# GpSimd takes the log addition and the product with u that VectorE made

### Which function is being tuned?

```python
delta = jax.nn.softplus(dt_r @ W_delta + b_delta)
...
def step(h, inps):
    u_t, dt, B_t, C_t = inps
    dA = jnp.exp(dt[:, :, None] * A)
    h = dA * h + (dt * u_t)[:, :, None] * B_t[:, None, :]
    y = jnp.einsum('bdn,bn->bd', h, C_t) + Dv * u_t
    return (h, y)
```

### Which lines change?

`steps` moves from the program of DVE to that of POOL, with the same waits, the same signals and the same places; it stands behind POOL's own odd drive of the step named, and is otherwise the same two operations.

```diff
--- before.py
+++ after.py
@@ block.vector
-            def steps(i, first, end):
-
-                for m in range(first, end):
-                    yield AT["delta", m, 0] + READ + 5.5
-                    v.wait_ge(dl_l.sem, dl_l.at(i, m + 1))
-                    tt(delta[:, m, :], delta[:, m, :], du[:, m, :], ALU.add).then_inc(dl_r.sem, 1)
-                    v.wait_ge(xc_in.sem, xc_in.at(i))
-                    v.wait_ge(dl_r.sem, dl_r.at(i, m + 1))
-                    tt(du[:, m, :], delta[:, m, :], u_of(m), ALU.mult).then_inc(du_r.sem, 1)
...
-                yield from steps(i, 0, NEAR)
...
-            scan(0, Beside(steps(0, NEAR, NK)), Beside(lead(1, (LOOP, 0))), Beside(shares(2)))
+            scan(0, Beside(lead(1, (LOOP, 0))), Beside(shares(2)))
...
-                scan(i, Beside(tail(i - 1)), Beside(steps(i, NEAR, NK)), Beside(lead(i + 1, (LOOP, i))), Beside(shares(i + 2)))
+                scan(i, Beside(tail(i - 1)), Beside(lead(i + 1, (LOOP, i))), Beside(shares(i + 2)))
...
-            scan(NB - 1, Beside(tail(NB - 2)), Beside(steps(NB - 1, NEAR, NK)))
+            scan(NB - 1, Beside(tail(NB - 2)))
@@ block.gpsimd
+            def steps(i, first, end):
+
+                for m in range(first, end):
+                    yield AT["delta", m, 0] + READ + 5.5
+                    pool.wait_ge(dl_l.sem, dl_l.at(i, m + 1))
+                    pool.tensor_tensor(delta[:, m, :], delta[:, m, :], du[:, m, :], ALU.add).then_inc(dl_r.sem, 1)
+                    pool.wait_ge(xc_in.sem, xc_in.at(i))
+                    pool.wait_ge(dl_r.sem, dl_r.at(i, m + 1))
+                    pool.tensor_tensor(du[:, m, :], delta[:, m, :], u_of(m), ALU.mult).then_inc(du_r.sem, 1)
...
-            go_on([Beside(lead(0, (FIRST, 0)))], END)
-            scan(0, Beside(lead(1, (LOOP, 0))))
+            go_on([Beside(lead(0, (FIRST, 0))), Beside(steps(0, 0, NEAR))], END)
+            scan(0, Beside(steps(0, NEAR, NK)), Beside(lead(1, (LOOP, 0))), Beside(steps(1, 0, NEAR)))
             with pool.Fori(1, NB - 1) as i:
-                scan(i, Beside(lead(i + 1, (LOOP, i))))
-            scan(NB - 1)
+                scan(i, Beside(steps(i, NEAR, NK)), Beside(lead(i + 1, (LOOP, i))), Beside(steps(i + 1, 0, NEAR)))
+            scan(NB - 1, Beside(steps(NB - 1, NEAR, NK)))
```

### Where does the old version spend its time?

How to read it: one execution, slowest core, us unless ns; L and a number is a source line. 1 busy time by engine, 2 the same in 40 slices (tenths; PEclk the granted TensorE clock), 3 DMA queues, 4 the chain that set the end, 5 groups by cost and what they waited for, 6 DMA issues and landing times. The chain is left out here.

```text
span 23572.4 us, 334260 instructions
## 1 busy us (share of the span) xinstructions
PE 19176.7 (81%) x100834; PEld 6983.9 (30%) x100834; DVE 19255.4 (82%) x17938; ACT 15757.3 (67%) x21216; POOL 6342.5 (27%) x3909
## 2 busy tenths in 40 slices
PE   5888888888888888888888888888888888888887
PEld 1323223232232232322322323223323232233232
DVE  5888888888888888888888888888888888888887
ACT  3666667666666676666666766666666666666674
POOL 1222222222222222222222222222222222222222
PEclk8888888888888888888888888888888888898887
DMA  5544555545455455454454555544545455455452
GB/s 149 134 129 131 134 130 133 134 132 132 130 133 131 129 133 134 131 133 129 132 133 129 134 131 133 132 129 131 134 129 133 133 133 133 128 134 133 130 132 75
DMA packets 1418386, 3083.51 MB, mean 131 GB/s; under 512 B 207811, under 2 KB 786695, under 8 KB 1407858
## 3 DMA queue, kind: packets, MB, share of 16 engines
q1 hardware_dynamic: 1372146, 2992.85, 48.1%
q10 hardware_dynamic: 44032, 64.26, 1.0%
HBM read 2796.25 MB, written 221.51 MB: 128 GB/s over the span
## 5 line engine op out<-in xcount | busy, mean ns | idle before, releaser
L1556 POOL TENSOR_TENSOR drive<-du,Bb 128x784 f32<-128x784 f32 x3072 | 5685.1, 1851 | 16370.9 <-DVE drive L1220 16370.9
L586 PE MATMUL state_sum<-state,fold 128*64 128x392 f32 x24576 | 5787.5, 600 | 557.2 <-DVE state L1364 549.1
L1364 DVE TENSOR_TENSOR_SCAN state<-decay_even,drive 128x784 f32<-128x784 f32 x3072 | 5500.4, 1790 | 119.1 <-ACT decay_even L919 1.6
L1364 DVE TENSOR_TENSOR_SCAN state<-decay,drive 128x784 f32<-128x784 f32 x3072 | 5471.5, 1781 | 0.2 <-POOL drive L1556 0.2
L1220 DVE TENSOR_TENSOR prod<-state_sum,Cb 128x784 f32<-128x784 f32 x3072 | 2957.8, 963 | 2958.7 <-PE state_sum L586 2956.4
L919 ACT ACTIVATE decay_even<-delta,alog 128x784 f32<-128x784 f32 x3072 | 2810.8, 915 | 3569.0 <-DVE state L1364 3548.7
L586 PE MATMUL scan_sum<-prod,fold 128*64 128x392 f32 x12288 | 2955.7, 562 | 2040.2 <-DVE prod L1220 2040.0
L586 PE MATMUL bank<-rep,taps 120*32 120x392 f32 x30720 | 3183.3, 536 | 309.1 <-ACT image L919 203.2
L1220 DVE TENSOR_TENSOR drive<-du,Bb 128x784 f32<-128x784 f32 x3072 | 2939.1, 957 | 240.7 <-ACT t L919 144.9
L586 PEld LDWEIGHTS state_sum<-state,fold 128*64 128x64 f32 x24576 | 1747.1, 157 | 3993.5 <-issue 2605.2
L919 ACT ACTIVATE decay<-delta,alog 128x784 f32<-128x784 f32 x3072 | 2883.8, 939 | 0.8
(11 more groups left out here) (169 smaller groups left out, 17473.6 us busy)
## 6 DMA issues: line engine op xcount, KB each, us to landing
Bb<-bc_rows SPq DMA_DIRECT2D x3072, 392.0 KB, 4.3
rep<-expanded_images SPq DMA_DIRECT2D x3840, 168.0 KB
Cb<-bc_rows SPq DMA_DIRECT2D x3072, 196.0 KB, 3.6
expanded_images<-image SPq DMA_DIRECT2D x1152, 112.0 KB, 2.5
rep<-conv_in_images SPq DMA_DIRECT2D x1152, 112.0 KB, 3.8
dwo<-in_pww SPq DMA_DIRECT2D x65, 1152.0 KB, 5.7
conv_in_images<-image SPq DMA_DIRECT2D x384, 112.0 KB, 3.1
xc<-xc ACTq DMA_DIRECT2D x384, 98.0 KB, 2.8
```

The lines of the kernel that those rows point to most:

```text
L586: return pe.matmul(out, lhsT, rhs, start=start, stop=stop)
L1364: v.tensor_tensor_scan(state[:, j % STATES, :], DP[:, 0:L] if j % 2 == 0 else decay[:, j // 2 % DECAYS, :], drive[:, j % 2, :], 0.0, ALU.m ...
L1556: pool.tensor_tensor(drive[:, j % 2, :], du[:, 2 * s + r, :], Bb[:, b % BSLOTS, :], ALU.mult).then_inc(drive_r.sem, 1)
```

### How long did it take before?

| | before |
|---|---|
| median of 3 runs | 23471.11 us (23461.38 to 23479.66) |
| the profiled execution, its own time | 23574.18 us |
| its span | 23572.4 us |
| PE busy | 19176.7 us (81%) |
| DVE busy | 19255.4 us (82%) |
| ACT busy | 15757.3 us (67%) |
| POOL busy | 6342.5 us (27%) |
| mean granted clock of PE | 0.88 |

### What was predicted before the run?

The path was taken to pass between DVE and PE, DVE unbroken except for the product's waits for PE's folded states. Block gains summed to 7.1 us of a sample, 64 x 7.1 = 450 us, giving 23020 us, range 22760 to 23300.

### Faster or slower?

Change in run time: -0.69%.

| | before | after |
|---|---|---|
| median | 23475.39 us (4 runs, 23461.38 to 23502.96) | 23295.28 us (4 runs, 23282.34 to 23395.07) |
| ratio | | 0.9931, 95% interval 0.9902 to 0.996 |
| profiled execution, its own time / its span | 23574.18 / 23572.4 us | 23395.07 / 23393.1 us |
| DVE busy | 19255.4 us | 19200.1 us |
| DVE idle (span less busy) | 4317.0 us | 4193.0 us |

The kernel became 180 us faster, 2.8 us of a sample. The forecast was 450 us, 23020 us with a range from 22760 to 23300. (The two profiled executions are 99 and 100 us slower than the medians.) The odd line of the table is the busy time of DVE: operations worth 739 us were taken off it, and it fell by 55 us.

What follows compares the result with a forecast made beforehand.

Steps and rivals of the forecast that it cites:

- That 739 us come off VectorE: DVE: two operations of 0.949 and 0.975 us leave it, six times for each of 64 samples, 739 us.
- That about 60% of this is won, 450 us, the rest going into waits for TensorE and a late odd drive: Whole kernel: 7.1 of 11.5 us of a sample won; behind block 2 the time goes into the product's wait for PE.
- the gains named for the single blocks: Per sample: 0.7 us for block 0, 1.9 block 1, nothing block 2, 1.5 block 3, 1.3 block 4, 1.7 block 5.
- That the moved operations cost 1.84 us each on GpSimd, in time in which it idles: POOL: priced like its own drive of the same shape, about 3.7 us a block, in pairs where it idles 3 to 9 us.
- That block 0 is held up by a late odd drive, for 1.2 us: Block 0: odd scan could start at 12225.7 but starts near 12226.9, POOL's odd drive ending near 12226.8; about 0.7 us won.
- The way to a slower kernel: POOL takes 3 us or more per operation, delaying odd drive and scan; near 23890 us; slower by over 0.2%: chance 0.07.

### Why was the prediction wrong?

The main cause of the measured outcome: GpSimd's additions and products read SBUF, and while one runs, a VectorE operation with both inputs in SBUF does not; whichever comes second waits. That, with 50 us on a one-input cast, made VectorE's remaining instructions 644 us longer, against the 739 us that were taken off it. With the moved operations cut to one column the kernel took 23004 us against 23441 us before; with the change it took 23293 us on the same chip. So about 437 us were to be had, and 289 us of them, two thirds, were lost. With memsets in place of the moved operations, which occupy GpSimd but read nothing, the kernel took 22898 us: by that measure 543 us were to be had and 396 were lost. Two kernels with equal values, in which GpSimd either read or only wrote, lay 583 us apart, 556 us of that in VectorE's busy time.

Point by point:

- *That 739 us come off VectorE* was right as far as instructions go: 384 additions and 384 products left it. As time of the engine it was wrong: its busy time fell from 19255.4 to 19200.1 us.
- *That about 60% of this is won, 450 us, the rest going into waits for TensorE and a late odd drive*: about right in its total for a kernel without the collision. The one-column kernel won 437 us, or 558 us between the two profiled spans, with VectorE's busy time 692 us down and its idle time 134 us up. No run measured the gains named for the single blocks.
- *That the moved operations cost 1.84 us each on GpSimd, in time in which it idles*: this is the step that failed. They took 2.18 and 2.66 us on the mean. More to the point, the step priced them for GpSimd alone and put what they do to VectorE at nothing, without a reason. That missing term is 644 us: 227 us on the odd scan (1781 to 1855 ns), 268 us on the even drive (957 to 1044 ns), the rest on two smaller groups.
- *That block 0 is held up by a late odd drive, for 1.2 us*: waits of about this size are there, 129 of them, 156.8 us in all, but in the sample looked at they stand behind blocks 3 and 5 (1.55 and 0.89 us) and not behind block 0. There the odd scan paid by its length, 3.43 us instead of 1.78, since it came just behind GpSimd's product:

```profile
11772.34 2.06 POOL L1546 TENSOR_TENSOR du<-delta,xc 128x784 f32<-128x784 f32 x1
11772.62 3.43 DVE L1354 TENSOR_TENSOR_SCAN state<-decay,drive 128x784 f32<-128x784 f32 x1
```

  With GpSimd occupied by memsets instead, such waits summed to 125.5 us, in a kernel 543 us faster than before; they are not what was lost.
- *The way to a slower kernel* asked for operations of 3 us or more and a late drive. GpSimd's product did take up to 3.45 us, because it waited itself. The danger was seen and its route was wrong: the loss came through the length of VectorE's instructions, not through a wait that a profile puts down to GpSimd.
- *The range, 22760 to 23300 us*: the measured 23295 us lies 5 us inside its upper end. That is luck and no merit of the working, which had nothing in it that takes back 644 us.

Could it be read before? Yes, in two places. The 1.84 us were taken from GpSimd's odd drive, which always runs beside the even scan and the product, the two operations of the pair that take an operand from PSUM. That row is GpSimd's speed where nothing collides. And the trace of before has one GpSimd operation that stands beside the odd scan, a power over 96x1 elements on the tile `gst`. Its line in the kernel before (duration ns min/median/max):

```profile
L1547 POOL TENSOR_TENSOR gst<-gst,eps x64: 552/2001/2002, 279.3 to 22997.5; 96x1 f32<-96x1 f32 x64
```

and one of these in the timeline before:

```profile
12129.50 1.79 DVE L1364 TENSOR_TENSOR_SCAN state<-decay,drive 128x784 f32<-128x784 f32 x1
12129.64 2.00 POOL L1547 TENSOR_TENSOR gst<-gst,eps 96x1 f32<-96x1 f32 x1 [3.56 <-DVE gst L1324]
```

It took 0.55 us where it was quickest and 2.00 us as a rule: it begins just after the scan and ends 0.35 us behind it. The one that took 0.55 us, at 279.26 us, stands before the first scan, with nothing of VectorE beside it. So the power needs no more than 0.55 us, and most of the 2.00 us is a wait for the scan.

Still open: why the kernel whose first GpSimd operation is delta - delta is 0.7% slower than the change, and why the kernel with memsets is 0.4% faster than the one with one column. Both differences lie mostly in VectorE's wait for TensorE's folded states (158 and 298 us more than in the two profiles of the change; 228 us less than with one column), with a slightly different mean granted clock of TensorE each time, and no run separates the two.

### What carries over to other kernels?

Before work is moved from VectorE to GpSimd, look at which VectorE instructions will run beside it. Where they have both inputs in SBUF, expect one of the two engines to wait; the full gain is to be expected only where VectorE idles or has an operand in PSUM beside the moved work. Here 3.7 us of GpSimd work a block made VectorE's instructions 1.7 us longer a block, against 1.9 us taken off. In a trace the collision shows as longer instructions on both engines, not as a wait: compare the mean and the maximum of the same instruction before and after, and distrust a busy time that falls by less than what was taken away.

### What did the runs show of the hardware?

- The wait of the collision is inside the recorded duration. VectorE's even drive ranged from 943 to 978 ns before and from 941 to 2603 ns after, and GpSimd's product from 1844 to 3452 ns, on the same shapes.
- A GpSimd memset of 128x784 (0.75 us) does not disturb VectorE's two-input operations, but it does disturb its cast from f16 to fp8 (a change of type, with one input). The timeline of the kernel with memsets of zeros in place of the moved operations:

```profile
11872.08 0.76 POOL L1546 MEMSET du<- 128x784 f32 x1
11872.33 1.63 DVE L1452 CAST work<-work 128x392 fp8e5<-128x392 f16 x2
11872.99 0.75 POOL L1549 MEMSET delta<- 128x784 f32 x1 [0.15 <-POOL du L1546]
11873.88 1.77 DVE L1355 TENSOR_TENSOR_SCAN state<-decay,drive 128x784 f32<-128x784 f32 x1
11873.88 0.76 POOL L1553 MEMSET du<- 128x784 f32 x1
```

  Two casts take 1.63 us beside the memsets and 0.61 to 0.63 us without; the odd scan beside the next memset takes its usual 1.77 us. The mean of a cast over the whole run went from 355 ns before to 445 ns in this kernel.
- GpSimd's subtraction with the same tile twice is quicker than its addition of two tiles: delta - delta took 1485 ns at the least, delta + du 1831 ns, both 128x784. Whether the tile taken twice or the subtraction makes it quicker was not tried.
- A GpSimd operation of one column is not free of waits either: 128x1 took 181 ns at the least and 513 ns on the mean. In one sample the addition took 0.19 us beside the product or beside nothing, and 1.04 and 1.05 us where it started beside the odd scan.
